# Attention value product with the probabilities as the stationary operand (token-major result, transposed afterwards), and a rearranged first step

### Which function is being tuned?

```python
x = x + attention(layernorm(x), ctx, ctx)     # qh = q@Wq+bq (16 heads), kh = k@Wk+bk, vh = v@Wv+bv (one head of 16)
#   scores = einsum("bhqd,bkd->bhqk", qh, kh) / sqrt(16);  p = softmax(scores)
#   out = einsum("bhqk,bkd->bhqd", p, vh) -> (b, q, 256);  out @ Wo + bo
x = x + relu(layernorm(x) @ W1 + b1) @ W2 + b2                    # inner width 1024
```

### What was edited?

The two operands of the value product change places. The probabilities `pT` of one unit and chunk (128 x 128) become stationary, and the masked values move: 17 columns per head (16 values and a column of ones for the denominator), 136 columns in the first chunk, where columns of zero clear the heads that it does not hold, and 34 or 51 in the others. A unit takes 5 matmuls, a step 40, where it was 16. The result has tokens in the partitions. VectorE takes the reciprocal of the denominators and multiplies, tile by tile; ScalarE's Ln and Exp are gone. The attention is then transposed on TensorE (8 transposes a step) and split into high and low parts from PSUM. In the first step the value products of all but two units run between the units, and the norm, query and residual work after it is put in another order; the second step starts with two feed-forward products ahead of its scores. In the last step the order of output product and feed-forward products differs, and in the setup the queries come ahead of the values.

```diff
-VB = HEADS // GH
-VQ = HH // 2
-VM = 4 * DH
+VW = DH + 1
+VH = 3
+VC = VH * VW
+
+CHUNK_HEADS = tuple((c * P // KEYS, min(HH, -(-(c + 1) * P // KEYS))) for c in range(PC))
+CHUNK_ORDER = (1, 3, 4, 2, 0)
+VZ = HH * VW - VC
...
+        def values_of_unit(k, first):
+
+            hf, t = divmod(k, NT)
+            if not first or t == NT - 1:
+                return s_ps[:, t, hf * HH * VW:(hf + 1) * HH * VW]
+            return g_ps[:, hf, t * HH * VW:(t + 1) * HH * VW]
+
...
+        def value_weight(c):
+
+            j = CHUNK_ORDER.index(c)
+            first, last = (0, HH) if c == 0 else CHUNK_HEADS[c]
+            return v_cur[:, j * VC:j * VC + (last - first) * VW]
...
+            def values_product(k, first=False):
+
+                hf, t = divmod(k, NT)
+                for c in range(PC):
+                    begin, end = (0, HH) if c == 0 else CHUNK_HEADS[c]
+                    last = nc.tensor.matmul(values_of_unit(k, first)[:, begin * VW:end * VW],
+                                            pT[:, hf, c, t * P:(t + 1) * P], value_weight(c),
+                                            start=(c == 0), stop=(c == PC - 1))
+                last.then_inc(pv_ps, 1)
+
+            def transpose_attention(i):
+
+                for t in range(NT):
+                    eng.wait_ge(att_done, 4 * i + max(t, 1) + 1)
+                    for c in range(KC):
+                        tr = nc.tensor.transpose(att_ps[:, c, t * P:(t + 1) * P],
+                                                 att[:, t, c * P:(c + 1) * P], ident[:, :])
+                        if t == NT - 1:
+                            tr.then_inc(attT_ps, 1)
+
+            def first_step():
+
                 for k in range(UNITS):
-                    if ffn:
-                        ffn_in(i - 1, k, ffn_before)
-                    transpose_unit(i, k, ffn)
+                    eng.wait_ge(sub_done, k + 1)
+                    if k >= 1:
+                        eng.wait_ge(e_done, k)
+                    transpose_unit(k)
+                    if FIRST_VALUES[k] == 0:
+                        eng.wait_ge(v_ready, 1)
+                    if FIRST_VALUES[k] is not None:
+                        values_product(FIRST_VALUES[k], True)
+                for k in LAST_VALUES:
+                    if k == UNITS - 1:
+                        eng.wait_ge(e_done, UNITS)
+                    values_product(k, True)
+                transpose_attention(0)
+                keep_warm(WARM_ATT, t_ps[:, 1, :])
+                eng.wait_ge(w_lo_pool, 1)
+                output_half(0, 0)
+                output_half(0, 1)
+                transpose_rows(xn, xn_done, xnT_ps, 1)
+                eng.wait_ge(xnT_lo, 4)
+                eng.wait_ge(x2_done, 2)
+                queries()
+                keep_warm(WARM_ROWS, g_ps[:, 1, :])
+                transpose_rows(xn2, xn2_done, x2nT_ps, 0)
+
+            def unit(i, k):
+
+                eng.wait_ge(sub_done, 8 * i + k + 1)
+                if k >= 1:
+                    eng.wait_ge(e_done, 8 * i + k)
+                transpose_unit(k)
+
+            def second_units():
+
+                eng.wait_ge(w_lo_pool, 1 + len(pieces))
+                ffn_in(0, 0, False)
+                ffn_in(0, 1, False)
+                scores_0(1)
+                ffn_in(0, 2)
+                scores_1(1)
+                for k in range(UNITS):
+                    unit(1, k)
+                    if k + 3 < FC:
+                        ffn_in(0, k + 3)
+                    elif k == UNITS - 3:
+                        eng.wait_ge(hf_done, FC - 1)
+                        eng.wait_ge(h_lo, 3)
+                        ffn_out_part(0, 0, 3)
+                    elif k == UNITS - 2:
+                        eng.wait_ge(h_lo, 6)
+                        ffn_out_part(0, 3, 6)
+
+            def step(i, more, second=False):
+
+                if second:
+                    second_units()
+                else:
+                    for k in range(UNITS):
+                        ffn_in(i - 1, k)
+                        unit(i, k)
 
                 eng.wait_ge(v_ready, i + 1)
-                for g in range(VB):
-                    if g % 2 == 0:
-                        eng.wait_ge(e_done, 8 * i + NT * (g // 2 + 1))
-                    for j in range(2):
-                        for pair in range(2):
-                            q = 2 * (g % 2) + pair
-                            last = nc.tensor.matmul(s_ps[pair * VM:(pair + 1) * VM, values_bank(g), :],
-                                                    v_cur[:, q, j, :], pT[:, g // 2, q + j, :],
-                                                    start=(j == 0), stop=(j == 1))
-                    last.then_inc(pv_ps, 1)
-                    if more and g == ROWS_AFTER:
+                for t in range(NT):
+                    if t == NT - 1:
                         eng.wait_ge(e_done, 8 * (i + 1))
-                        transpose_rows(xn, xn_done, xnT_ps, i + 1)
-                if not ffn:
-                    keep_warm(WARM_ROWS)
+                    values_product(t)
+                    values_product(NT + t)
+                if more:
+                    transpose_rows(xn, xn_done, xnT_ps, i + 1)
+                    transpose_attention(i)
+                    eng.wait_ge(h_lo, 8 * i)
+                    if second:
+                        ffn_out_part(0, 6, FC).then_inc(y_ps, 1)
+                    else:
+                        ffn_out(0)
+                    ffn_out(1)
                     eng.wait_ge(xnT_lo, 2 * (i + 2))
-                    eng.wait_ge(att_done, 8 * i + 4)
+                    output(i)
                     queries()
-                    eng.wait_ge(w_lo_pool, 1)
+                    ffn_out(2)
+                    transpose_rows(xn2, xn2_done, x2nT_ps, i)
+                    scores_0(i + 1)
+                    ffn_out(3)
+                    scores_1(i + 1)
                 else:
                     eng.wait_ge(h_lo, 8 * i)
...
+                    ffn_out_part(0, 0, 2)
+                    transpose_attention(i)
+                    ffn_out_part(0, 2, FC).then_inc(y_ps, 1)
+                    output(i)
+                    ffn_out(1)
                     ffn_out(2)
+                    ffn_out_part(3, 0, 6)
+                    transpose_rows(xn2, xn2_done, x2nT_ps, i)
+                    ffn_out_part(3, 6, FC).then_inc(y_ps, 1)
+
...
+            def exponential(i, k):
+                hf, t = divmod(k, NT)
+                eng.wait_ge(subT_ps, 8 * i + k + 1)
+                nc.scalar.activation(pT[:, hf, :, t * P:(t + 1) * P], subT.rearrange("p (c t) -> p c t", t=P),
+                                     ACT.Exp, scale=SCALE).then_inc(e_done, 1)
+
+            def first_step():
 
                 for k in range(UNITS):
+                    exponential(0, k)
+                    if k < len(pieces) - EARLY_PIECES:
+                        weight_high(EARLY_PIECES + k)
+                att_high(0, 0)
+                att_high(0, 1)
+                inv_std(0, 1)
+                rows_high(xnT, xnT_ps, xnT_hi, 1)
+                inv_std(1, 0)
+                query_high(1, 0)
+                rows_high(x2nT, x2nT_ps, x2nT_hi, 0)
+                query_high(1, 1)
+
...
-                for g in range(VB):
-                    eng.wait_ge(pv_ps, 4 * i + g + 1)
-                    hf = g // 2
-                    for pair in range(2):
-                        num, den = pair_rows(g, pair)
-                        nc.scalar.activation(rden[num, hf, :], s_ps[den, values_bank(g), :], ACT.Ln).then_inc(log_done, 1)
-                    if not more and g == VB - 1:
-                        att_high(i, 0)
-                    bank = bank_rows(g)
-                    eng.wait_ge(log_done, 8 * i + 2 * (g + 1))
-                    nc.scalar.activation(rden[bank, hf, :], rden[bank, hf, :], ACT.Exp, scale=-1.0).then_inc(inv_done, 1)
-                    if more and g == ROWS_AFTER:
-                        rows_high(xnT, xnT_ps, xnT_hi, i + 1)
-                if more:
-                    att_high(i, 0)
+                    rows_high(xnT, xnT_ps, xnT_hi, i + 1)
+                att_high(i, 0)
                 att_high(i, 1)
...
             def att_high(i, hf):
-                eng.wait_ge(att_done, 8 * i + 4 * hf + 4)
-                nc.scalar.activation(attT[:, HI, hf, :], att[:, hf, :], ACT.Copy).then_inc(att_hi, 1)
+                eng.wait_ge(attT_ps, 2 * i + hf + 1)
+                nc.scalar.activation(attT[:, HI, hf, :], att_ps[:, hf, :], ACT.Copy).then_inc(att_hi, 1)
...
+            def attention(i, t, first=False):
+                eng.wait_ge(pv_ps, 8 * i + (max(UNITS - 2, 2 * (t + 1)) if first else 2 * (t + 1)))
+                values = values_of_tile(t, first)
+                per_head = rden[:, t, :].rearrange("p (f h) -> p f h", h=HH)
+                nc.vector.reciprocal(per_head, values[:, :, :, DH]).then_inc(den_inv, 1)
```

(201 more changed lines are left out.)

120 lines of the change are left out of this document (43 added, 77 removed).

### What does the profiler show before the change?

How to read it: one execution, slowest core, us unless ns; L and a number is a source line. 1 busy time by engine, 2 the same in 40 slices (tenths; PEclk the granted TensorE clock), 3 DMA queues, 4 the chain that set the end, 5 groups by cost and what they waited for, 6 DMA issues and landing times.

```text
span 400.9 us, 7045 instructions
## 1 busy us (share of the span) xinstructions
PE 387.5 (97%) x2514; PEld 314.6 (78%) x2514; DVE 290.8 (73%) x567; ACT 233.8 (58%) x400; POOL 160.7 (40%) x170
## 2 busy tenths in 40 slices
PE   7878889999999999999999999999999999999997
PEld 7754678679984998769985898859985799849787
DVE  4797988498965897498965898578974987636541
ACT  3658726774469346783368545793367744692460
POOL 3753028621384026720386024830286213830210
PEclk9999999999999999999999999999999999999999
DMA  4900010000200010000200002000200000000101
GB/s 123 300 6 2 2 52 2 1 2 28 79 0 2 28 53 26 0 0 26 78 0 0 26 4 74 0 0 26 78 0 0 0 26 26 2 0 2 52 2 52
DMA packets 13303, 11.85 MB, mean 30 GB/s; under 512 B 2739, under 2 KB 13031, under 8 KB 13287
## 3 DMA queue, kind: packets, MB, share of 16 engines
q1 hardware_dynamic: 12743, 11.60, 9.1%
q10 hardware_dynamic: 544, 0.03, 0.1%
HBM read 7.44 MB, written 4.19 MB: 29 GB/s over the span
## 4 chain that ended last, share of the span: by engine, by line
PE 84%; DVE 7%; ACT 5%; SPq 2%; DMA 1%; issue 1%; DVEq 0%
PE g_ps L279 40%; PE s_ps L386 11%; PE t_ps L364 8%; PE s_ps L301 8%; PE s_ps L279 7%; PE t_ps L279 5%; PE t_ps L287 3%; ACT rden L558 2%; DVE s_sub L684 2%; DVE qT L657 1%; DMA wo_raw<-in_L_xattn_Wo_dram 1%; ACT rden L563 1%; DVE smax L680 1%; SPq L236 1%; DVE st L624 1%
## 5 line engine op out<-in xcount | busy, mean ns | idle before, releaser
L279 PE MATMUL g_ps<-x2nT,w 128*128 128x512 f32 x384 | 98.8, 394 | 0.8 <-DVE x2nT L650 0.8
L826 POOL TENSOR_TENSOR hT<-h_f,hT 128x512 fp32r<-128x512 f32 x56 | 72.1, 1287 | 56.1 <-ACT h_f L535 55.0
L544 ACT ACTIVATE pT<-t_ps 128x640 f32<-128x640 f32 x60 | 42.4, 706 | 69.3 <-PE t_ps L364 68.8
L279 PEld LDWEIGHTS g_ps<-w,hT 128*128 128x128 f32 x648 | 76.0, 188 | 6.2 <-issue 5.7
L279 PEld LDWEIGHTS g_ps<-x2nT,w 128*128 128x128 f32 x384 | 68.6, 188 | 13.6 <-ACT h_f L535 1.4
L279 PE MATMUL g_ps<-w,hT 128*128 128x256 f32 x648 | 78.2, 278 | 0.0
L680 DVE TENSOR_REDUCE smax<-s_ps 128x8 f32<-128x616 f32 x64 | 50.9, 795 | 22.3 <-PE s_ps L301 21.5
L386 PE MATMUL s_ps<-pT,v_cur 128*64 128x512 f32 x256 | 58.2, 598 | 0.0
L798 POOL TENSOR_TENSOR xb<-x_sb,bo_bc 128x1024 f32<-128x1024 f32 x8 | 19.1, 2388 | 95.2 <-DVE xn L644 95.2
L684 DVE TENSOR_TENSOR s_sub<-s_ps,smax 128x616 f32<-128x616 f32 x64 | 51.2, 800 | 5.6
L301 PE MATMUL s_ps<-k_cur,qT 128*128 128x308 f32 x256 | 51.2, 321 | 1.3 <-DVE qT L657 1.3
(11 more groups left out here) (90 smaller groups left out, 445.2 us busy)
## 6 DMA issues: line engine op xcount, KB each, us to landing
x_sb<-in_x_dram SPq DMA_DIRECT2D x7, 512.0 KB, 3.5
out_dram<-x2b SPq DMA_DIRECT2D x14, 256.0 KB, 2.1
w_raw<-in_L_ffn_W_dram SPq DMA_DIRECT2D x2, 1024.0 KB, 8.4
x_sb<-in_x_dram SPq DMA_DIRECT2D x2, 256.0 KB, 3.4
out_dram<-x2b SPq DMA_DIRECT2D x4, 128.0 KB, 1.7
ctx_sb<-in_ctx_dram SPq DMA_DIRECT2D x1, 308.0 KB
wq_raw<-in_L_xattn_Wq_dram SPq DMA_DIRECT2D x1, 256.0 KB, 4.8
wo_raw<-in_L_xattn_Wo_dram SPq DMA_DIRECT2D x1, 256.0 KB, 5.0
```

Of the source, the lines that this page charges most:

```text
L279: last = nc.tensor.matmul(o, lhs(a, s), rhs(b, s), start=(j == 0), stop=(j == n - 1))
L544: nc.scalar.activation(pT[:, hf, :, t * P:(t + 1) * P], src, ACT.Exp, scale=SCALE).then_inc(e_done, 1)
L826: nc.gpsimd.tensor_tensor(hT[:, LO, k, :], h_f[:, k % 2, :], f(hT[:, HI, k, :]), ALU.subtract).then_inc(h_lo, 1)
```

### How long did it take before?

| what | value |
|---|---|
| time, median of 3 (lowest, highest) | 402.77 us (402.7, 403.49) |
| time of the profiled execution, its span | 402.62 us, 400.9 us |
| TensorE (PE) busy | 387.5 us, 97% of the span |
| TensorE weight loads (PEld) busy | 314.6 us, 78% |
| VectorE (DVE), ScalarE (ACT), GpSimd (POOL) busy | 290.8 us, 233.8 us, 160.7 us |
| granted TensorE clock, mean | 1.0 |
| chain that ended last, by engine | PE 84%, DVE 7%, ACT 5% |

### Faster or slower?

Slower: a run takes 5.3% more time than it did.

The changed kernel takes 424.88 us (median of 4, 424.69 to 425.31) against 403.13 us for the kernel before (now median of 4, 402.7 to 404.33): a ratio of 1.0531, 95% interval 1.0508 to 1.0554, slower by 5%. The profiled execution took 424.75 us, with a span of 423.0 us. So the direction was forecast, but the time lies 0.9 us above the range, and the loss of 21.8 us is 1.7 times the 13 forecast.

What follows compares the result with a forecast made beforehand. The prediction took TensorE to bound every steady step and the first step to be a chain of waits. It summed 402.8 + 18 (seven steps) - 5 (first step) to about 416 us, range 404 to 424.

Steps and rivals of the forecast that it cites:

- the 13 forecast: Whole kernel: 18 us lost in steady steps less 5 gained in the first, 402.8 to about 416 us; slower 0.81.
- What sets the value product's time: Steady-step value product: loading stationary operands sets the pace; 80 records cost 8.5 to 9.8 us, 1.3 to 2.6 more.
- whatever moves: Value product on TensorE: loading sets a record's pace regardless of moving columns, at most 0.122 us, some 0.105 estimated.
- The transposes: Steady step on TensorE: eight transposes of the attention come on top of the value product, about 1.0 us.
- The sum for a step: Steady step: value product and transposes together add 2.3 to 3.6 us, 16 to 25 us over seven steps.
- ScalarE's and VectorE's relief: Steady steps: TensorE bounds them, so the Ln and Exp that ScalarE loses are off the path.
- The first step: First step, a chain of waits: value product to residual shrinks from 15.7 us, units lengthen; net gain 4 to 6 us.
- within 1 us: Setup and tail: claimed to stay within 1 us.
- The way to the other side: Value product: overlapping loads, about 0.075 us a record, product about 6 us, total 398 us; faster by over 0.2% 0.15.

### Why the loss was forecast, and why it came out larger

**The main cause.** The kernel is slower because TensorE, which is busy for all of each steady step, got 2.62 us more work in it: the value product went from 7.17 to 8.92 us, and 0.87 us of transposes were added. Seven steps contain that, 7 x 2.62 = 18.3 us of a span that grew by 22.1, from 400.9 to 423.0 us. All but 1.1 of the 22.1 us lie behind the first feed-forward product. With the clock held at 2.4 GHz throughout, by dummy matmuls in two gaps, the kernel still took 420.77 us, 18 above before, and with half of the columns loaded in each value product, and half of its result left out, 405.58 us.

**What sets the value product's time: right.** The forecast said that loading the stationary operand sets the pace whatever moves, and put 80 records (two for each of 40 fp32 matmuls) at 8.5 to 9.8 us. They took 8.92, or 0.112 us each. With only 64 of 128 stationary columns loaded, the loads behind 34 or 51 moving columns came 58 ns apart, and all 80 took 5.66 us a step; with 136 columns moving in each record, more than twice as many in all, the product took 9.28 us. So for 64 of the 80 records the time goes with the columns loaded. "Whatever moves" holds, by my estimate, only up to about 130 columns: a record with 136 took 116 ns with 64 columns loaded and with 128. By these figures I estimate 0.87 ns for a column loaded (112 over 128) and 0.85 for one moved (116 over 136). The old form loaded 64 columns for every 512 that moved, in 32 records and two at a time side by side (two loads 5 to 7 ns apart, a pair every 0.42 us); the new one loads 128 columns for every 34 to 136. The Trainium skill, TensorE: Matmul & The Clock Gate, section "LDWEIGHTS (loading the stationary operand)", has a load time of columns / 1.2 ns, by which I estimate 107 ns for 128 columns and 53 for 64; the traces agree, with 5 ns more in both cases. The same page of the Trainium skill, section "Step-by-step: what each phase is for", says that the next weights load while a matmul runs; the trace agrees, with 116 ns and not the sum for a record of 136 columns.

**The transposes: right.** About 1.0 us a step was forecast and 0.87 measured. With six of the eight left out the step fell by 0.53 us, so they lie on TensorE's path. The sum for a step, 2.3 to 3.6 us, held at 2.85. For seven steps the forecast named 16 to 25 us and then took 18, under the middle, without a reason; the product and the transposes came to 18.3, and all that lies behind the first feed-forward product to 21.0.

**ScalarE's and VectorE's relief: right.** It was put at nothing in the steady steps, and 59 us less work on ScalarE and 25 us less on VectorE shortened none of them, since TensorE is busy for all of them, 46.00 of 46.01 us before. In the first step, where ScalarE's Ln and Exp stood in the chain before from 34.70 to 43.34 us, it is part of the 5.2 us told below; no run shows how large a part.

**The first step: wrong, and this is the step that failed.** A net gain of 4 to 6 us was forecast for the first step; it brought a loss of 1.1 us at the first feed-forward product, which starts at 57.62 us and not at 56.49. The forecast's mechanism is there: from the first transposes to the residual the stretch shrank from 28.97 us (19.56 to 48.53) to 23.80 (20.77 to 44.57), by 5.2, inside the 4 to 6. What it did not see is what lies on either side of that stretch:

- The stretch from the residual to the first feed-forward product was taken to stay at 8.0 us and took 13.05. The new order puts the queries into it, which before ran in a wait ahead of the residual, and the transposes of the second norm stand behind them and five dummy matmuls. That alone is 10.18 us, as the kernel with 13 dummy matmuls ahead of the queries shows, in which the clock stays up.
- The other 2.9 us are the clock: ahead of the queries TensorE waits 2.95 us for VectorE's rows, the granted clock goes to 0.5, and the queries take 5.49 us in place of 2.75.
- In the setup the new order opens another wait, of 2.2 us, and the clock falls there as well; the first transposes start at 20.77 us and not at 19.56. With nine dummy matmuls in that wait too they start at 19.77, so the forecast's setup "within 1 us" missed by the fall of the clock.
- The first two scores of the second block, about 1.1 us on TensorE, moved from the first step's waits into the second step, where TensorE is full.

By sum: 1.2 us in the setup, less 5.2 gained, 5.1 lost behind the residual and 1.1 of scores make a loss of about 2.2 us where a gain of 5 stood in the forecast. That is 7.2 of the 9.1 us by which the forecast's 13 fell short of the 22.1 by which the span grew. The rest is in parts that no run follows up: about 0.2 us a step beside the value product and the transposes.

**The way to the other side** that the forecast named, records of about 0.075 us each, did not come: in the value product the loads of 128 fp32 columns come 0.110 to 0.117 us apart, as in the setup of the kernel before (0.112).

### What carries over to other kernels?

Before exchanging the operands of a matmul, count the columns to be loaded beside the columns that move: where fewer columns move behind each load than it takes to cover the load (here 0.112 us for 128 fp32 columns), the load is the price, and columns saved in the moving operand are worth nothing. Work taken off engines that end no wait gives nothing back where TensorE is full. And when instructions are put in another order, look for every wait that opens on TensorE and at the clock behind it: two waits of 2 to 3 us cost 4.1 us here, which 22 dummy matmuls gave back.

### What was not expected of the hardware?

- The granted clock fell to 0.5 (1.2 GHz of 2.4) behind two waits of TensorE of 2.2 and 2.95 us, in a kernel whose TensorE is busy for 97% of the span; with both waits filled by dummy matmuls it stayed at 1.0. Behind the wait in the first step it doubled the time of the queries, from 2.75 to 5.49 us.
- The fall in the setup seems to have had no fixed length: the same kernel, with only that gap open, ran at a mean clock of 0.996 in one execution and 0.992 in three, 422.06 us against 423.4 to 423.5. With both gaps closed four executions lay within 0.2 us.
